# Two-layer decoder kernel: the grouped output product in three fp32r passes, its weights split during the first cross-attention

**Trace summary.** One profiled execution on the slowest core, in us unless ns is written; L12 is line 12 of the kernel. 1 busy time (PEld: TensorE's weight loads), 2 busy tenths in 40 slices (PEclk: granted clock), 3 DMA queues, 4 the chain that ended last, 5 costly groups with the idle time before them and its releaser, 6 DMA issues.

```text
span 230.3 us, 4543 instructions; the slowest of 8 cores (228.3 to 230.3 us)
## 1 busy us (share of the span) xinstructions
PE 214.0 (93%) x1845; PEld 165.0 (72%) x1845; DVE 137.5 (60%) x293; ACT 124.2 (54%) x235; POOL 73.1 (32%) x74
## 2 busy tenths in 40 slices
PE   8989999799999999999997889999999899997992
PEld 7443667678868995986763646788887798754992
DVE  1379997746899226457499596494325327645344
ACT  2032567775666216456387695726664564454444
POOL 1748159699950000000000000224436060294000
PEclk9999999999999999999999999999999999999998
DMA  6999984980069916400000000920000000000001
GB/s 164 263 339 315 359 299 149 302 290 7 4 208 315 323 68 174 194 0 4 0 3 3 3 1 0 279 100 3 0 0 0 0 3 3 0 4 0 0 3 46
DMA packets 3621, 24.33 MB, mean 106 GB/s; under 512 B 560, under 2 KB 1040, under 8 KB 2320
## 3 DMA queue, kind: packets, MB, share of 16 engines
q1 hardware_dynamic: 3600, 24.04, 32.7%
HBM read 23.77 MB, written 0.26 MB: 104 GB/s over the span
## 4 chain that ended last, share of the span: by engine, by line
PE 55%; DVE 20%; ACT 14%; DMA 4%; issue 3%; POOL 1%; SPq 1%; DVEq 0%
PE ps L875 7%; PE ps L670 5%; PE ps L1004 5%; DMA S<-in_a_qrot 4%; PE ps L624 4%; PE ps L1092 4%; PE ps L514 3%; PE ps L554 3%; PE ps L889 3%; PE ps L571 3%; PE ps L1053 2%; ACT S L1362 2%; PE ps L1022 2%; PE ps L633 1%; PE ps L650 1%
## 5 line engine op out<-in xcount | busy, mean ns | idle before, releaser
L435 POOL TENSOR_TENSOR S_r<-S,S_r 128x1024 fp32r<-128x1024 f32 x4 | 9.6, 2398 | 96.5 <-ACT S_r L1440 96.5
L1134 ACT ACTIVATE S<-ps 128x512 f32<-128x512 f32 x38 | 22.2, 593 | 32.2 <-PE ps L488 11.9
L875 PE MATMUL ps<-HL_r,S_r 128*128 128x256 f32 x136 | 18.3, 284 | 0.7 <-ACT HL_r L1327 0.6
L875 PEld LDWEIGHTS ps<-HL_r,S_r 128*128 128x128 f32 x136 | 16.9, 189 | 1.9 <-issue 1.4
L514 PE MATMUL ps<-S,VT 128*64 128x256 f32 x128 | 15.8, 387 | 0.0
L624 PEld LDWEIGHTS ps<-S 128*64 128x64 f32 x384 | 12.6, 137 | 3.2 <-issue 2.9
L1004 PE MATMUL ps<-OT,S 128*128 128x256 f32 x64 | 14.5, 379 | 0.0
L1769 DVE SCALAR_TENSOR_TENSOR OT<-ps,late,OT 128x256 f32<-128x256 f32 (+1 forms) x14 | 6.8, 483 | 12.6 <-ACT OT L1336 12.6
L624 PE MATMUL ps<-S 128*64 128x64 f32 (+1 forms) x384 | 13.7, 224 | 0.1
L1004 PEld LDWEIGHTS ps<-OT,S 128*128 128x128 f32 x64 | 11.9, 190 | 1.5
L1336 ACT ACTIVATE OT<-ps,late 128x256 f32<-128x256 f32 (+1 forms) x14 | 6.6, 475 | 11.6 <-PE ps L875 11.0
(11 more groups left out here) (250 smaller groups left out, 518.2 us busy)
## 6 DMA issues: line engine op xcount, KB each, us to landing
S<-in_x_q SPq DMA_DIRECT2D x2, 2048.0 KB, 17.5
S<-in_x SPq DMA_DIRECT2D x1, 3072.0 KB, 14.4
S<-in_l_o SPq DMA_DIRECT2D x1, 3072.0 KB, 20.1
S<-in_x_o SPq DMA_DIRECT2D x2, 1024.0 KB, 15.9
S<-in_l_comp SPq DMA_DIRECT2D x1, 2048.0 KB, 11.3
S<-in_f SPq DMA_DIRECT2D x1, 2048.0 KB, 10.1
S<-in_x_k SPq DMA_DIRECT2D x2, 512.0 KB, 9.4
S<-in_x_v SPq DMA_DIRECT2D x1, 1024.0 KB, 13.3
```

The source lines that it names most:

```text
L435: g.tensor_tensor(x1q_lo[:, :, cut], x1q_w[:, :, cut], x1q_hi[:, :, cut].bitcast(F32), ALU.subtract).then_inc(q1_wlo, 1)
L875: last = mm(ps[:, 2 + 2 * s + j % 2, 0:CN], w[s][:, k, j * P:(j + 1) * P], x[:, k, :], start=n == 0 and k == 0, stop=n == len(gu) - 1 and ...
L1134: act_(dst, bank(b), ACT.Copy).then_inc(step_free[b], 1)
```

**Timings so far.**

| what | value |
|---|---|
| device time, median of 3 | 231.88 us (231.20 to 232.21) |
| profiled execution, its own time | 232.04 us |
| its span, slowest core | 230.3 us (cores 228.3 to 230.3) |
| TensorE busy | 214.0 us (93%) |
| VectorE busy | 137.5 us (60%) |
| ScalarE busy | 124.2 us (54%) |
| GpSimd busy | 73.1 us (32%) |
| share of the chain that ended last: TensorE, VectorE, ScalarE | 55%, 20%, 14% |
| share of the chain in the group product (L1004) | 5% |
| granted TensorE clock, mean of a core | 0.993 to 0.999 |

**Reference program.**

```python
c_out = attend(c_scores, valid[None, None], sink, ck, 'bhtn,bnd->bhtd')
sw_scores = jnp.einsum('bhtd,bsd->bhts', q, k_sw) * scale
sw_scores = CAP * jnp.tanh(sw_scores / CAP)
sw_out = attend(sw_scores, sw_mask[None, None], sink, v_sw, 'bhts,bsd->bhtd')
ao = (c_out + sw_out).transpose(0, 2, 1, 3).reshape(b, t, G, H // G * D)
inter = jnp.einsum('btgf,gfi->btgi', ao, Wg)
return inter.reshape(b, t, G * INTER) @ Wo
...
x = _layernorm(x + _L0_xattn_ref(...), axis=-1)
x = _layernorm(x + _L0_ffn_ref(...), axis=-1)
x = _layernorm(x + _L1_attn_ref(...), axis=-1)
```

**Change tried.** The group product reads weights and inputs as a high part (rounded to fp32r) and a low part (the rest), in three passes. ScalarE makes the high parts of the weights into region S4, and GpSimd the low parts in place in S6, between the last units of the first cross-attention. For this S4 is freed: the compressor's weights and the low part of the first cross-attention's outputs move to S5. The load of the group weights goes ahead of that of the second queries' weights, and its last third follows behind them. ScalarE now copies both banks of weighed values (high parts), and VectorE makes the low parts of both by subtraction from PSUM.

```diff
--- before.py
+++ after.py
@@ -133,7 +133,7 @@
         S2, S2r = two_types("S2", 4096)
         S3, S3r = two_types("S3", 8192)
         S4, S4r = two_types("S4", 4096)
-        S5 = sb("S5", [P, 4096])
+        S5, S5r = two_types("S5", 4096)
         S6, S6r = two_types("S6", 6144)
         S7, S7r = two_types("S7", 6144)
         X = sb("X", [P, NT, D])
@@ -196,7 +196,7 @@
         x0q_lo = x1q_lo = view(S2r, 0, KD, H * HD)
         VO = S3[:].rearrange("p (q b n) -> p q b n", b=CB, n=D)
 
-        kT0, comp_w, kT1 = view(S4, 0, H, CN), view(S4, 0, 16 * KD, HD), view(S4, 0, KV, CN)
+        kT0, comp_w, kT1 = view(S4, 0, H, CN), view(S5, 0, 16 * KD, HD), view(S4, 0, KV, CN)
 
         kraw, qT = view(S5, 0, NT, H, HD), view(S5, 0, H, CN)
 
@@ -204,6 +204,7 @@
         k0T, q0T, v0bd = view(S6, 2048, CN), view(S6, 2304, 2, CN), view(S6, 2816, CB, 32)
         kbd, e0 = view(S6, 2944, CB, 8 * T), view(S6, 4992, 2, 8 * T)
         wg_w, wo_w = view(S6, 0, H, D), view(S6, 4096, 8, D)
+        wg_lo, wg_hi = view(S6r, 0, H, D), view(S4r, 0, H, D)
         f1d = [view(S6r, 0, 6, D), view(S6r, 6 * D, 6, D)]
 
         W0 = S7r
@@ -223,8 +224,8 @@
         SQ1 = OT[:].rearrange("p (s i a m) -> p s i a m", s=2, i=2, a=2)
         silu_b = view(OT, 0, 2, CN)
         ot_hi = OTr[:].rearrange("p (s l q n) -> p s l q n", s=2, l=2, q=2)
-        ot_lo = S4r[:, 0:2048].rearrange("p (s l q n) -> p s l q n", s=2, l=2, q=2)
-        OTu = OT[:].rearrange("p (s t h m) -> p s t h m", s=2, t=NT, h=4)
+        ot_lo = S5r[:, 0:2048].rearrange("p (s l q n) -> p s l q n", s=2, l=2, q=2)
+        OTu_hi, OTu_lo = (r[:].rearrange("p (s t h m) -> p s t h m", s=2, t=NT, h=4) for r in (OTr, HLr))
         rrows = [view(VT[:].rearrange("p a b -> p (a b)"), 0, CN)] * 2 + [view(PT, 0, CN)]
         PT0, OT0 = view(PT, 0, 512), view(PT, 512, 2, P)
         PTx = PT[:].rearrange("p (s q t m) -> p s q t m", s=2, q=2, t=NT)
@@ -340,10 +341,11 @@
             load(view(S1, 6144, 2048), a["l1_up"], d_up)
 
             sp.wait_ge(step_mm, step_no["q0", NP - 1] + 1)
+            load(view(S6, 0, 4096), a["l1_o"][:, 0:4096], d_l1o)
             load(S2[:], a["x1_q"], d_x1q)
-            load(view(S6, 0, 6144), a["l1_o"], d_l1o)
+            load(view(S6, 4096, 2048), a["l1_o"][:, 4096:6144], d_x1q)
             sp.wait_ge(y_done, 2)
-            load(S4[:], a["l1_comp"], d_comp)
+            load(S5[:], a["l1_comp"], d_comp)
 
             sp.wait_ge(y_done, 3)
             load(kwB, a["kw_row"].partition_broadcast(16), d_kw)
@@ -429,6 +431,10 @@
                 g.tensor_copy(pick_t(sinkexp8), sinkexp[:].rearrange("p (q l) -> p q l", l=2)).then_inc(tables_done, 1)
             first_weights(range(3, N_F0))
 
+            for c in range(NU):
+                heads = slice(4 * c, 4 * c + 4)
+                g.wait_ge(w_high, 2 + NU + c + 1)
+                g.tensor_tensor(wg_lo[:, heads], wg_w[:, heads], wg_hi[:, heads].bitcast(F32), ALU.subtract).then_inc(w_low, 1)
             for c in range(NU):
                 cut = slice(512 * c, 512 * c + 512)
                 g.wait_ge(q1_whi, c + 1)
@@ -991,18 +997,20 @@
 
             def group_product(u):
 
-                pe.wait_ge(U3.ot_v, u + 1)
-                pe.wait_ge(U3.ot_a, u + 1)
+                pe.wait_ge(U3.ot_a, 2 * u + 2)
+                pe.wait_ge(w_low, 2 + NU + u + 1)
                 if u == 0:
-                    pe.wait_ge(d_l1o, 16)
                     pe.wait_ge(r_rq, 3)
                     wait_copied(pe, *LAST_V1[7])
                 else:
                     pe.wait_ge(g_cp, u)
                 for half in range(KD):
-                    for h in range(4):
-                        last = mm(ps[:, 7, half * CN:(half + 1) * CN], wg_w[:, 4 * u + h, half * P:(half + 1) * P], OTu[:, u % 2, :, h, :],
-                                  start=h == 0, stop=h == 3, skip_group_check=True)
+                    for n, (w, x) in enumerate(((wg_hi, OTu_hi), (wg_lo, OTu_hi), (wg_hi, OTu_lo))):
+                        if half == 0 and n == 2:
+                            pe.wait_ge(U3.ot_v, 2 * u + 2)
+                        for h in range(4):
+                            last = mm(ps[:, 7, half * CN:(half + 1) * CN], w[:, 4 * u + h, half * P:(half + 1) * P], x[:, u % 2, :, h, :],
+                                      start=n == 0 and h == 0, stop=n == 2 and h == 3, skip_group_check=True)
                 last.then_inc(g_mm, 1)
 
             def project(u):
@@ -1010,6 +1018,7 @@
                 pe.wait_ge(g_cp, u + 1)
                 if u == 0:
                     pe.wait_ge(y_read, 4)
+                    pe.wait_ge(d_x1q, 32)
                 if u == NU - 1:
                     for t in range(NT):
                         for half in range(KD):
@@ -1306,10 +1315,21 @@
             turned1(0)
             weighed(1)
             turned1(1)
+
+            def group_high(c):
+                if c == 0:
+                    act.wait_ge(d_l1o, 16)
+                    act.wait_ge(U1.s_done, NU)
+                act_(wg_hi[:, 4 * c:4 * c + 4], wg_w[:, 4 * c:4 * c + 4], ACT.Copy).then_inc(w_high, 1)
+
             turned_pairs(U1, 2)
+            group_high(0)
             weighed(2)
+            group_high(1)
             turned_pairs(U1, 3)
+            group_high(2)
             weighed(3)
+            group_high(3)
 
             act.wait_ge(y_done, 2)
             values_copy("v1", 0, 0)
@@ -1428,12 +1448,13 @@
                 act.wait_ge(U3.v_done, u + 1)
                 if u >= 2:
                     act.wait_ge(U3.o_done, u - 1)
-                act_(OTu[:, u % 2, 1].rearrange("p h m -> p (h m)"), bank(1), ACT.Copy).then_inc(U3.ot_a, 1)
+                for t in range(NT):
+                    act_(OTu_hi[:, u % 2, t].rearrange("p h m -> p (h m)"), bank(t), ACT.Copy).then_inc(U3.ot_a, 1)
                 if u + 2 < NU:
                     exp3(u + 2)
 
                 if u == 0:
-                    act.wait_ge(d_x1q, 16)
+                    act.wait_ge(d_x1q, 32)
                     act.wait_ge(rope_done, NP)
                     act.wait_ge(d_ck, 16 * CB)
                 cut = slice(512 * u, 512 * u + 512)
@@ -1833,10 +1854,12 @@
             v.wait_ge(const_a, 1)
 
             def out_copy3(u):
-                v.wait_ge(U3.v_done, u + 1)
                 if u >= 2:
                     v.wait_ge(U3.o_done, u - 1)
-                v.tensor_copy(OTu[:, u % 2, 0].rearrange("p h m -> p (h m)"), bank(0)).then_inc(U3.ot_v, 1)
+                for t in range(NT):
+                    v.wait_ge(U3.ot_a, 2 * u + t + 1)
+                    rows = lambda x: x[:, u % 2, t].rearrange("p h m -> p (h m)")
+                    tt(rows(OTu_lo), bank(t), rows(OTu_hi).bitcast(F32), ALU.subtract).then_inc(U3.ot_v, 1)
 
             def front3(u):
                 e = E[:, u % 2]
```

**Estimate beforehand.** TensorE was taken as nearly always busy in the loop, with the path also through ScalarE and VectorE. Terms +0.9 - 2.0 + 0.5 gave -0.6 us, hence 231.1 us, range 229.9 to 232.3.

**After the run.** The kernel now needs 0.55% more time.

The changed kernel takes 233.31 us (median of 20, before 231.72 in the same comparison). The ratio is 1.0055, with a 95% interval from 1.0035 to 1.0075: 0.55% slower by the ratio, about 1.3 us; the two medians lie 1.6 us apart. The forecast was 231.1 us with a range up to 232.3. Some executions of any of these kernels fall into a slower state of the chip (two of the 20 here, at 255.58 and 233.27 us), and the ratios and the counts of core spans leave them out.

A forecast was written before the change was run, and what follows sets the result against it.

The forecast's parts named there:

- A group product gets 0.4 to 0.6 us cheaper in three fp32r passes.: Second layer's first unit loop: 16 fp32 matmuls, 3.47 us, become 24 fp32r, about 3.1 us, at best 2.9.
- Two ScalarE copies with a subtraction behind each delay VectorE's read of the scores of unit 2, and with it the weighing of unit 1, by 0.9 us.: In that loop, copies and subtractions take 1.99 us from 143.54 to 145.53; VectorE must read the scores at 144.65.
- The first group product, number 0, saves nothing; TensorE's idle time grows instead.: Before unit 1's weighing, which already waits for ScalarE and slips 0.9 us, so product 0's saving becomes idle time.
- Sum for the work alone, -0.6 us, with the best rate -0.9.: Whole change: +0.9 for the slip, -2.0 over four products, +0.5 for unused product 0.
- The weight split beside the first cross-attention costs nothing on the path.: Four ScalarE copies of about 1 us in idle time, 74.7 to 82.8; four GpSimd subtractions of 2.4 us, over by about 86.
- The slower outcome: Unit 3's weighing waits on ScalarE's queue and masking meets GpSimd's subtraction: another 1 to 1.5 us, 232.6; slower had chance 0.13.

**Why the prediction was wrong.**

The main cause of the measured outcome: TensorE, short of work for 1.66 us before the weighing of unit 1, is granted half its clock (0.50, 1.2 GHz) for 3 to 7 us afterwards on many cores (seven of eight in the profiled execution; in all 18 executions compared, 74 of 144 cores have a mean clock below 0.99, in the kernel before none of 184), and since the slowest of eight sets the time, nearly every execution pays. On the five cores whose clock is low longest, the stretch from the scores of unit 2 to the end of the loop takes 31.9 to 32.0 us; it was 30.3 before, and on the core of the same execution that kept its clock it is 29.4. With that stand-still filled by 13 useless matmuls and nothing else altered, the kernel took 230.78 us, 0.5% less than the kernel before on that chip (232.01), not 0.55% more, and the clock stayed at 0.99 or more on all cores. The kernel before, with 6 of 16 matmul instructions of its first group product left out so that nearly the same stand-still (1.62 us) arises, got slower, to 233.7.

- **A group product gets 0.4 to 0.6 us cheaper in three fp32r passes.** Right, and a little more: 2.82 to 2.85 us on the chain, where it was 3.47, so 0.62 to 0.65.
- **Two ScalarE copies with a subtraction behind each delay VectorE's read of the scores of unit 2, and with it the weighing of unit 1, by 0.9 us.** Right in kind, a little too large: measured from the start of the scores of unit 2, VectorE reads them at 1.95 us (before 1.21), and the weighing starts at 6.67 us (before 5.95). The slip is 0.7.
- **The first group product, number 0, saves nothing; TensorE's idle time grows instead.** The first half held, and the idle time did grow, from 0.33 to 1.66 us. The step that failed is to have booked that longer idle time at no cost of its own. It was priced as a saving that is lost; it also took the clock away, which cost up to 2.6 us on a core (31.9 to 32.0 against 29.4).
- **Sum for the work alone, -0.6 us, with the best rate -0.9.** At the full clock the stretch takes 29.4 against 30.3 us, so -0.9, the better end. It is the slip of 0.7 us less savings of 1.65 us, read from weighing to weighing on the core with the full clock (0.5 in unit 1, 0.5 in unit 2, 0.65 to the end of the loop). The run with the filler is 1.2 us below the kernel before as a whole (0.4 to 2.0 by its interval).
- **The weight split beside the first cross-attention costs nothing on the path.** Borne out by the trace: from the third set of scores of the first cross-attention to the scores of unit 2 of the loop the slowest core takes 83.1 us in both kernels (60.31 to 143.44 before, 60.18 to 143.26 after), and the first of its four high-part copies, at 74.41, did not hold up the next copy of weighed values at 76.01.
- **The slower outcome was forecast by another way**, a queue on ScalarE before unit 3 and VectorE meeting GpSimd, for 232.6 us. TensorE did not wait for ScalarE before unit 3 in the changed kernel. The meeting with GpSimd is real, in the kernel before as well: behind the second group product the masking, 0.68 us alone, is on the chain for 1.12 us there (slowest core) and for 1.31 in the changed kernel on the core with the full clock. With the scores read ahead of the low parts, the masking behind the first product took 2.13 us and opened a new wait. But it isn't what made the change slow: with it, that core still gains 0.9 us over the stretch.

The Trainium skill, "TensorE: Matmul & The Clock Gate", section "Part 1: The HAM clock gate (the "warmup" mystery)", tells of two states, 1.2 and 2.4 GHz, set by how busy TensorE has been recently, and of a check that runs on freely beside the kernel, so that the same kernel meets it at another place each time. The trace agrees as far as it reaches: read in slices of 0.5 us the clock is 0.50 or 1.00 wherever it does not change, and one and the same stand-still of 1.66 us cost one core of the profiled execution nothing and its neighbours up to 2.6 us. What decides which core is hit was not tried and stays open.

The Trainium skill, "SBUF — State Buffer", section "🔬 SBUF: two separate sides", says that a VectorE operation with two SBUF inputs and a GpSimd operation that reads SBUF lock each other out for a whole instruction. The trace agrees here: the masking that began 0.8 us into a GpSimd subtraction of 2.35 us ended 0.55 us behind it, where it takes 0.68 us alone, so that nearly all of its work came after GpSimd was done.

**What to carry to other kernels.**

Where TensorE is the busy engine, a saving on it that leaves the next wait in place turns into idle time, and idle time there can have a price of its own (here 1.3 us more of it cost up to 2.6 us at the low clock): look at the granted clock after every wait that a change lengthens, core by core, and count the slowest core. Before a product is made shorter, see what the next one waits for and shorten that first: here a ScalarE copy of weights for a later stage, 0.95 us, stood right ahead of the copy that the weighing waits for, in both kernels; to put it behind was not tried. A test with useless matmuls in the gap, which nothing waits for, tells in one run whether the clock or the path is at fault.

**What the runs showed of the hardware that was not expected.**

- A single stand-still of 1.62 to 1.66 us, in a loop where TensorE is otherwise busy, was followed by a clock of 0.50 on seven of eight cores of the changed kernel and on five of eight of the kernel before with its product cut; after one of 1.05 us (and one of 0.75 us some 10 us earlier) it was seen on one core of eight, and with 0.33 us in the kernel before, on none. In the changed kernel the clock was back at 1.00 by 158 us on every core, some 8 us after the stand-still.
- The loss was larger the longer the clock stayed low: 0.9 us (30.3 against 29.4) on two cores of the changed kernel, 2.6 on five, and 3.2 (33.08 against 29.84) on four cores of the kernel before with its product cut.
- Leaving out 1.3 us of matmuls made the kernel before 0.43% slower (interval 0.03 to 0.82%).
